# The fourth step of a DLRM tower in two units of 128 rows, with a unit's transposes placed behind the first layer

## The diff under test

`WHOLE` becomes 3, so step 3 too is made of two units of 128 rows, and there are thirteen units. In every unit that goes through `unit(u)` TensorE issues both halves of the first layer, then the transposes of the unit ahead, then the second layer's first half, and only then the spreads of chunks 0 and 1; the second layer's second half follows these. Before, the transposes stood between the first layer's halves, and the whole second layer behind the spreads of chunks 0 and 1. ScalarE's order of copies follows: `a0`, `a1`, `eT`, `b` in place of `a0`, `eT`, `a1`, `b`. The last two units keep their order.

```diff
-WHOLE = 4
+WHOLE = 3
 UNITS = [(s, 0, W) for s in range(WHOLE)] + [(s, at, P) for s in range(WHOLE, STEPS) for at in (0, P)]
...
     if u < LAST:
-        return before + [a0] + ([("eT", u)] if u > 1 else []) + [a1, b] + ([] if third_layer_last(u) else [y])
+        return before + [a0, a1] + ([("eT", u)] if u > 1 else []) + [b] + ([] if third_layer_last(u) else [y])
...
-            def second_layer(u):
+            def second_layer(u, halves=(0, 1)):
                 wd = UNITS[u][2]
                 if u < LAST:
-                    bank_of_b, full = fill("b", u)
-                    dst, done = [bank_of_b, bank_of_b], [full, full]
+                    if 0 in halves:
+                        fill("b", u)
+                    k, _ = scratch("b", u)
+                    dst, done = [sc[k], sc[k]], [sc_full[k], sc_full[k]]
...
-                for half in range(2):
+                for half in halves:
...
             def unit(u):
                 first_layer(0, u - 1)
+                first_layer(1, u - 1)
                 if u > 1:
                     transpose_e(u)
-                first_layer(1, u - 1)
+                second_layer(u - 1, (0,))
                 if u > 1:
                     spread_e(u, 0)
                     spread_e(u, 1)
-                second_layer(u - 1)
+                second_layer(u - 1, (1,))
                 spread_e(u, 2)
```

## The computation

```python
e = jnp.stack([tbl_0[ids[:, 0]], ..., tbl_15[ids[:, 15]]], axis=1)          # 2048 x 16 x 16
A = jnp.repeat(r_x0, 16, axis=1)                                           # 2048 x 624 x 16
Bm = jnp.repeat(e, 39, axis=2).reshape(2048, 16 * 39, 16)
z = jnp.einsum('bnh,bnd,nk,khd,kd->bkh', A, Bm, alpha, w, hv[..., 0])      # 2048 x 16 x 16
h = jnp.concatenate([z.reshape(2048, -1), dense_ctx], axis=1)              # 2048 x 272
h = jnp.maximum(h @ W_top1 + b_top1, 0.0)                                  # 512
h = jnp.maximum(h @ W_top2 + b_top2, 0.0)                                  # 256
y = h @ W_top3                                                             # 1
```

## The kernel as it stood

| what | value |
|---|---|
| median of 3 runs (lowest to highest) | 225.35 us (224.46 to 226.75) |
| profiled execution, its own time | 224.32 us |
| span of the profiled execution | 222.5 us |
| granted TensorE clock, mean over the span | 0.985 |
| TensorE matmul busy | 191.0 us (86%) |
| VectorE busy | 145.5 us (65%) |
| ScalarE busy | 54.6 us (25%) |
| GpSimd busy (gathers) | 155.7 us (70%) |
| first layer, each half of a unit, 256 rows / 128 rows | 1.99 us / 1.16 us |
| second layer, a whole unit, 256 rows / 128 rows | 3.62 us / 2.00 us |
| last gather starts | 206.0 us |
| the last two units begin on TensorE (first chunk transposed) | 193.33 us |

### Profiler output for the unedited kernel

The page is one execution under the profiler, slowest core; times in us unless marked ns, Lnnn a source line. Parts: engine busy times, 40 slices in busy tenths (PEclk is TensorE's granted clock), DMA queues, the critical chain, the costliest instruction groups (busy, mean ns, idle before and its releaser), DMA issues. The chain is left out here.

```text
span 222.5 us, 4929 instructions
## 1 busy us (share of the span) xinstructions
PE 191.0 (86%) x2082; PEld 140.8 (63%) x2082; DVE 145.5 (65%) x158; ACT 54.6 (25%) x154; POOL 155.7 (70%) x164
## 2 busy tenths in 40 slices
PE   0087989989989983999899899999897699999986
PEld 0053558835548742774685487969695669779865
DVE  3489999999999950099369649365463274563450
ACT  2300170241313211210411132323232123233314
POOL 4877777777777777777777777777777777777100
PEclk9999999999999998599999999999999999999999
DMA  6769999999977899999599689999319911110000
GB/s 159 188 189 354 387 279 288 274 240 369 273 158 134 228 320 307 202 366 293 117 284 345 140 171 352 217 301 290 62 10 349 224 18 7 11 7 9 6 0 0
DMA packets 36478, 44.12 MB, mean 198 GB/s; under 512 B 26685, under 2 KB 30025, under 8 KB 33225
## 3 DMA queue, kind: packets, MB, share of 16 engines
q1 hardware_dynamic: 30800, 41.36, 63.8%
q0 software_dynamic: 5120, 1.32, 5.8%
q10 hardware_dynamic: 536, 1.13, 1.7%
HBM read 38.52 MB, written 5.28 MB: 197 GB/s over the span
## 5 line engine op out<-in xcount | busy, mean ns | idle before, releaser
L356 POOL DMA_INDIRECT e_nat<-in_tbl_dram,ids x160 | 155.5, 972 | 51.0 <-issue 48.5
L536 DVE TENSOR_TENSOR prod<-x_even,bank 128x1024 f32<-128x1024 f32 (+1 forms) x30 | 45.3, 1571 | 35.6 <-issue 34.2
L536 DVE TENSOR_TENSOR prod<-x_odd,bank 128x1024 f32<-128x1024 f32 (+2 forms) x31 | 45.4, 1523 | 25.9 <-issue 25.9
L569 PE MATMUL bank<-late,small_parts 125*64 125x512 bf16 x216 | 35.2, 396 | 14.9 <-DVE late L512 13.6
L647 PE MATMUL bank<-prod,c_all 128*32 128x128 f32 (+1 forms) x960 | 44.0, 313 | 3.8 <-DVE prod L536 3.7
L512 DVE TENSOR_SCALAR late<-x_odd,const 125x2048 bf16<-125x2048 f16 x54 | 36.4, 745 | 2.0 <-DMA x_odd<-idx 1.6
L676 PE MATMUL bank<-z,late 128*128 128x128 f32 (+1 forms) x192 | 34.4, 326 | 3.1 <-ACT z L421 2.7
L647 PEld LDWEIGHTS bank<-prod,c_all 128*32 128x32 f32 x960 | 24.7, 109 | 18.4 <-DVE prod L536 8.9
L569 PEld LDWEIGHTS bank<-late,small_parts 125*64 125x64 bf16 x216 | 18.2, 112 | 27.5 <-issue 14.0
L676 PEld LDWEIGHTS bank<-z,late 128*128 128x128 f32 x192 | 28.1, 197 | 8.2 <-ACT z L421 6.4
L693 PE MATMUL bank<-h,late 128*128 128x128 f32 (+1 forms) x192 | 30.6, 312 | 0.0
(11 more groups left out here) (40 smaller groups left out, 107.1 us busy)
## 6 DMA issues: line engine op xcount, KB each, us to landing
x_even<-x_by_f SPq DMA_DIRECT2D x12, 1024.0 KB, 9.4
x_odd<-x_by_f SPq DMA_DIRECT2D x12, 1024.0 KB, 9.2
x_by_f<-x_t SPq DMA_DIRECT2D x32, 160.0 KB
x_nat<-in_r_x_dram SPq DMA_DIRECT2D x8, 624.0 KB, 6.4
e_nat<-in_tbl_dram,ids POOLq DMA_INDIRECT x160, 2.5
x_odd<-idx SPq DMA_DIRECT2D x4, 512.0 KB, 6.9
prod<-in_sel_a_dram SPq DMA_DIRECT2D x1, 1280.0 KB, 11.1
x_odd<-idx ACTq DMA_DIRECT2D x2, 512.0 KB, 4.5
```

The costliest lines, as they stand in the source:

```text
L356: nc.gpsimd.indirect_dma_start(e_nat[:, g, n * D:(n + 1) * D], None, T[f"tbl_{t}"], bass.IndirectOffsetOnAxis(ap=ids[:, g, t:t + 1], axis= ...
L536: nc.vector.tensor_tensor(into[:, h:h + rows], x[:, h:h + rows], e, ALU.mult).then_inc(prod_ready, 1)
L569: ins = nc.tensor.matmul(LOOKUP_BANK[pair][g][64 * side:64 * side + 64, :], parts, onehot[n % NOH][0:VP, g * 512:(g + 1) * 512], start=c = ...
```

## Timing with the edit

Slower: a run takes 1.4% more time than it did.

The kernel became slower: 228.16 us median of 10 runs (225.39 to 232.25) against 223.94 us of the kernel before (10 runs), a ratio of 1.0141 with a 95% interval of 1.0087 to 1.0195. The ratio leaves out the executions in a slower state, those more than 1.5% above the fastest of their kernel, and the medians keep them. The profiled execution took 226.94 us, its span 225.0 us against 222.5.

The account below looks back on a forecast made before the run. A loop of TensorE and VectorE was taken to bound half units, about 1 us longer each; the last two units begin at 196.5 instead of 193.3 us. Of 3 to nearly 6 us lost, 4 was taken: 229.3 us, range 226.8 to 231.8.

Parts of the forecast that it names:

- The waits for gathers take up some of it: At 174.28 us: the wait of 2.82 us for gathers gives back, once, what was lost until there.
- the term put at 2 us: Near 88.52 us: the first layer's second half runs inside the transposes' wait for gathers, which may gain 2 us.
- the one put at 0.5 us: Near 88.52 us: shorter idle time may spare the slow matmuls behind it, raising the gain from 2 to 2.5 us.
- the case that nothing is gained at 88 us: Whole kernel: nearly 6 us more instead of 3 if the stretch at 88 us gains nothing.
- this addition: Whole kernel: 4 us of loss taken, between 3 us and the nearly 6 without a gain at 88 us.

## Review

### Why the prediction was right, and where its reasons were wrong

**The cause.** The kernel is slower because the new order lengthens the way from a unit's `z` to its first spread. In a half unit, counted from the first layer's start to VectorE's first product, it was 3.17 us before and 4.07 us after, and all that follows it stayed the same: five products of 5.74 us together, and 6.95 us from the first product to the unit's end. So each half unit that does not wait for gathers went from 10.12 to 11.02 us. The 0.90 us lie ahead of the transposes: the new order issues the first layer's second half before them, so they start 1.89 us into the unit in place of 0.99, and from them to the first spread it is 1.13 us as before. Done alone, with the fourth step whole, the new order gave a ratio of 1.0135 (1.0053 to 1.0217); both parts together gave 1.0141 (1.0087 to 1.0195), and the split alone 1.0018 (0.9967 to 1.0068). From the start of the fourth step to the last two units it was 85.45 us before, 89.85 with the order alone and 90.68 with both.

**Slower, and by about 1 us per half unit: right.** It was foretold that a unit is a loop which TensorE and VectorE close together, so that a delay of the first spread appears whole at the unit's end. The products and what follows them did keep their 6.95 us. The forecast was 11.1 us per half unit and 13.8 us for the one behind a wide unit; they took 11.02 and 13.71 us. TensorE was forecast to idle about 1 us more in a half unit; it idled 0.51 us more (1.00 against 0.49) and was busy 0.39 us more with the same matmuls. The forecast starts (105.4, 119.2, 130.3, ..., 196.5 us) were each met within 0.6 us: 105.23, 118.94, 129.95, ..., 195.91.

**Which part causes the delay: wrong.** The prediction put it on the second layer's first half, the half second layer for short, which the change places ahead of the spread, and said that the first layer's second half only trades places with the transposes. That trade by itself costs the whole 0.90 us. With the half second layer put back behind the spreads and the transposes left where the change puts them, half units still took 11.02 us and the ratio was 1.0140 (1.0038 to 1.0243). Before, TensorE did the first layer's second half between the transposes and the spread, while ScalarE copied the transposes out. In the new order that half (`a1`) stands ahead of the transposes and covers nothing; without the half second layer TensorE waits 0.75 us there for the copy. The half second layer only fills that time. Alone it costs nearly as much: with the transposes put back between the first layer's halves, and the half second layer still ahead of the spread, half units took 10.93 us, and the ratio was 1.0294 (1.0208 to 1.0380). The two parts do not add up; either makes a half unit 0.8 to 0.9 us longer, and the second hides in the first. So the size, about 1.0 us foretold and 0.90 measured, was right by luck: half a second layer and half a first layer of 128 rows happen to take the same 0.91 us of TensorE (154.10 to 155.01, 150.70 to 151.61). The Trainium skill, "TensorE: Matmul & The Clock Gate", section "Step-by-step: what each phase is for", says that matmuls stay in program order and only weight loads are pulled ahead. The trace agrees: in the kernel with the transposes put back between the halves ScalarE had the first half of `eT` copied out at 149.71 us (149.44 + 0.27), and the spread that reads it began at 150.73, behind the eight matmuls of the second layer that were issued ahead of it and began at 149.83.

**The waits for gathers take up some of it: right, as an amount.** The four half units of the sixth and seventh steps lost 4 x 0.90 = 3.6 us, yet the two steps took 43.92 us against 43.84. The waits of 0.46 and 2.82 us for gathers were gone; a later TensorE finds the rows landed. Ten gathers, one each 1.25 us, feed a half unit in 12.5 us, which is more than either 10.12 or 11.02 us, so TensorE gains on the gathers, and a later arrival is paid for only where no wait follows. With the split alone the fourth step and the first half of the fifth took 33.25 us on TensorE against 31.48, and this 1.8 us did not show in the time either.

**The stretch at 88 us: right size by luck, wrong reason.** There the transposes wait for gathers. It was forecast to gain 2 us because the first layer's second half now runs inside that wait, and up to 2.5 us if the clock held. The unit behind it began 2.65 us earlier (105.23 against 107.88), and all of that is the clock: the term put at 2 us gave nothing, and the one put at 0.5 us gave the whole. From the transposes to VectorE's first product it was 6.44 us before (88.52 to 94.96) and is 3.76 us after (88.55 to 92.31); but the next unit of the kernel before, at full clock, needed 3.73 us for the same (109.71 to 113.44). VectorE's first products of the two units before, then the one after:

```profile
94.96 11.08 DVE L536 TENSOR_TENSOR prod<-x_even,bank 128x2048 f32<-128x2048 f32 x5 [14.02 <-issue]
...
113.44 11.08 DVE L536 TENSOR_TENSOR prod<-x_odd,bank 128x2048 f32<-128x2048 f32 x5 [5.80 <-issue]
```

```profile
92.31 11.08 DVE L536 TENSOR_TENSOR prod<-x_even,bank 128x2048 f32<-128x2048 f32 x5 [11.36 <-issue]
```

Behind a wait, the old order puts half a first layer between transposes and spread, the new one half a second layer, 1.89 us each. So a wait for gathers takes the cost of the new order away and gives no gain beside that. The stretches of the kernel before, then of the kernel after (columns: stretch, its length, busy time and instructions of each engine, granted clock, DMA share, GB/s):

```profile
88.50:92.80 4.30, 4.28 (x12) 3.54 (x13) 0.00 (x0) 0.65 (x2) 3.27 (x4) 0.50 1.00 231
```

```profile
88.00:93.00 5.00, 4.45 (x25) 3.67 (x26) 0.69 (x1) 0.65 (x2) 3.78 (x5) 1.00 0.97 223
```

Before, TensorE stood idle for 3.44 us and then ran at a granted clock of 0.50, which is 1.2 GHz; after, the idle time was 1.76 us and the clock stayed at 2.4 GHz. It did not stay in every execution: the mean granted clock was 1.000 in six of twelve of the kernel after, and in none of thirteen of the kernel before (0.977 to 0.992).

**The size.** By the forecast starts of the units the kernel loses 3.2 us; the two traces differ by 2.5 us, and the ratio is worth 3.2 us of 223.94 (1.9 to 4.4). The forecast then took 4 us, for the case that nothing is gained at 88 us. In the traces the gain there was 2.65 us, so this addition has nothing that answers to it, but the interval does not tell 3.2 from 4. The forecast of 229.3 us was also counted from 225.35 us, the median of three executions, where ten gave 223.94. The measured 228.16 us lies within 226.8 to 231.8.

### What to carry to other kernels

Find the loop that carries the result from one unit to the next, and ask of each engine's queue what stands between the loop's links. Independent work moved into that way lengthened each unit here by 0.8 to 0.9 us, which is about as long as the moved matmuls take (0.91 us). A transpose also needs its copy out of PSUM before its result can be used (1.13 us from the transposes to the first spread here), so independent work belongs between the two and not ahead of them. Two reorderings that each lengthen the same link do not add, so judge each alone.

### What was not expected of the hardware

The length of an idle time did not tell whether the clock would fall. Behind 3.44 us (the kernel before, near 88 us) the granted clock was 0.50. Behind 2.82 us (the same kernel, near 174 us) it stayed at 1.00, and so it did behind 2.87 us with the order alone, near 90 us. With the split alone it fell behind a shorter idle time, 2.67 us near 88 us, and with the half second layer put back behind the spreads it fell behind 2.05 us near 89 us and, four transposes later, another 0.56 us (granted clock 0.56 from 89.89 to 93.27 us). The stretch with the order alone, then that with the split alone:

```profile
90.00:94.00 4.00, 4.00 (x24) 3.33 (x25) 0.34 (x1) 0.65 (x2) 3.08 (x4) 1.00 0.81 187
```

```profile
88.00:93.00 5.00, 4.63 (x17) 3.88 (x18) 0.00 (x0) 1.20 (x4) 3.77 (x5) 0.66 0.96 191
```

The longest of the late waits for gathers fell into a stretch in which the DMA engines were full. In the kernel before, the loads of `x` for the last step were issued from 165.78 us on, and while TensorE waited until 174.28 us the DMA share was 1.03:

```profile
171.00:174.30 3.30, 0.48 (x6) 0.29 (x4) 0.00 (x0) 0.62 (x2) 2.68 (x3) 1.00 1.03 343
```

The Trainium skill, "DMA: Bandwidth & Descriptors", section "Issuing engines are not separate DMA queues", says that DMAs started by different engines run on the same 16 DMA engines and interleave; the share of 1.03 beside the wait fits that. But full engines are not the whole of it: the rows that TensorE waited for at 161.23 us also came 5.2 us after their last gather was issued (156.03), and there the DMA share was 0.19:

```profile
157.00:161.30 4.30, 3.35 (x53) 2.40 (x52) 1.40 (x2) 1.15 (x4) 3.10 (x4) 1.00 0.19 27
```

No run moved the loads alone, so why those gathers were late stays open.
